# Row passes and value eviction on ScalarE, the value bias folded into the output bias, paired masks, GpSimd planned apart from VectorE's SBUF jobs

**Profile.** The page is one execution under the profiler, slowest core; times in us unless marked ns, Lnnn a source line. Parts: engine busy times, 40 slices in busy tenths (PEclk is TensorE's granted clock), DMA queues, the critical chain, the costliest instruction groups (busy, mean ns, idle before and its releaser), DMA issues.

```text
span 4123.1 us, 57870 instructions
## 1 busy us (share of the span) xinstructions
PE 3656.7 (89%) x21300; PEld 1920.1 (47%) x21300; DVE 3191.6 (77%) x6061; ACT 1916.1 (46%) x3471; POOL 1289.3 (31%) x918
## 2 busy tenths in 40 slices
PE   4899989999888989988899899998988999899966
PEld 2344444544444444454544445444454544445435
DVE  9877877787787778878787777877778788776835
ACT  2454544445444544545455454444545455454531
POOL 5214233242332424224142332423224132331223
PEclk7899999999999999999999999999999999999987
DMA  7141322323232331323323332331313313322010
GB/s 130 27 87 28 63 45 50 58 45 60 43 55 40 63 54 31 63 39 56 58 36 54 51 53 49 54 57 37 63 32 63 58 31 59 50 48 44 22 26 11
DMA packets 158188, 205.51 MB, mean 50 GB/s; under 512 B 44036, under 2 KB 98004, under 8 KB 157908
## 3 DMA queue, kind: packets, MB, share of 16 engines
q1 hardware_dynamic: 157908, 201.82, 28.8%
HBM read 63.78 MB, written 17.89 MB: 20 GB/s over the span
## 4 chain that ended last, share of the span: by engine, by line
PE 52%; DVE 27%; DMA 6%; issue 5%; ACT 4%; POOL 4%; SPq 3%; DVEq 0%; POOLq 0%; ACTq 0%
PE banks L681 8%; PE banks L814 8%; PE banks L704 7%; PE banks L664 7%; PE banks L798 6%; DVE banks L1094 5%; PE banks L791 5%; ACT arena L865 3%; DMA xa<-in_x 3%; PE banks L760 3%; PE banks L807 2%; SPq L552 2%; DMA sums<-oT 2%; PE banks L772 2%; PE banks L729 2%
## 5 line engine op out<-in xcount | busy, mean ns | idle before, releaser
L865 ACT ACTIVATE arena<-banks 128x512 f32<-128x512 f32 (+1 forms) x2432 | 1291.4, 582 | 1175.8 <-PE banks L667 748.5
L1094 DVE CUSTOM_DVE_ANT_0 banks<-banks,mask 128x640 f32<-128x640 f32 (+3 forms) x1024 | 1032.6, 1042 | 65.3 <-PE banks L704 58.1
L664 PE MATMUL banks<-qa,ka 105*128 105x512 bf16 (+3 forms) x3072 | 833.9, 332 | 95.7 <-ACT arena L865 70.8
L704 PE MATMUL banks<-ka,qa 102*128 102x512 bf16 (+3 forms) x3072 | 762.8, 335 | 124.7 <-DVE top L1094 87.4
L681 PE MATMUL banks<-arena,va 128*17 128x512 f32 (+3 forms) x6144 | 648.9, 497 | 20.5 <-ACT arena L865 16.4
L664 PEld LDWEIGHTS banks<-qa,ka 105*128 105x128 bf16 x3072 | 281.0, 98 | 657.0 <-ACT arena L865 370.9
L704 PEld LDWEIGHTS banks<-ka,qa 102*128 102x128 bf16 x3072 | 258.7, 99 | 466.6 <-DVE top L1094 162.1
L999 POOL TENSOR_TENSOR hid<-hid,tm 128x704 f32<-128x704 f32 x128 | 217.3, 1698 | 714.2 <-DVE hid L1068 714.2
L1092 DVE TENSOR_REDUCE top<-banks 128x2 f32<-128x768 f32 (+3 forms) x384 | 381.2, 1039 | 57.0 <-PE banks L709 55.4
L814 PE MATMUL banks<-wdT,hqT 128*128 128x256 f32 x1536 | 371.4, 393 | 2.9 <-ACT hqT L908 2.8
L791 PE MATMUL banks<-wguT,xqT 128*128 128x352 f32 x1024 | 333.7, 472 | 0.7 <-ACT xqT L899 0.7
(11 more groups left out here) (146 smaller groups left out, 4894.1 us busy)
## 6 DMA issues: line engine op xcount, KB each, us to landing
qa<-parts SPq DMA_DIRECT2D x384, 128.0 KB, 4.5
ka<-parts SPq DMA_DIRECT2D x384, 128.0 KB, 5.2
xa<-in_x SPq DMA_DIRECT2D x16, 1024.0 KB, 10.0
rsumT<-rsum_dram SPq DMA_DIRECT2D x64, 256.0 KB
onT<-oT SPq DMA_DIRECT2D x256, 64.0 KB, 4.3
xr<-in_x SPq DMA_DIRECT2D x64, 256.0 KB, 2.7
out_x<-xr SPq DMA_DIRECT2D x64, 256.0 KB, 6.3
ffn_rows<-rows_dram SPq DMA_DIRECT2D x16, 384.0 KB, 7.7
```

Source lines behind the costliest of these rows:

```text
L664: mm = pe.matmul(ps[:, m * w:(m + 1) * w], ka[g][0:KT, h, kt * P:(kt + 1) * P], qa[g][0:KT, h, q0:q0 + w], start=heads < G, stop=heads == ...
L704: mm = pe.matmul(ps[:, at:at + z - a], qa[g][0:KS, h0 + m, qt * P:(qt + 1) * P], ka[g][0:KS, h0 + m, a:z], start=qt > 0, stop=qt == 0 or h ...
L865: nc.scalar.activation(probs[:, s % P_SLOTS, j * heads:(j + 1) * heads, 0:w], ps[:, 0:heads * w].rearrange("p (h q) -> p h q", h=heads), A ...
L1094: nc.vector.tensor_tensor_reduce(out=ps, in0=ps, in1=mask[:, S - w:S], scale=1.0, scalar=MASKED, op0=ALU.add, op1=ALU.max, accum_out=tops) ...
```

**Old kernel.**

| | before |
|---|---|
| median time, us | 4124.66 |
| the profiled execution's own time, us | 4125.13 |
| its span, us | 4123.1 |
| TensorE matmul (PE) busy, us | 3656.7 (89%) |
| VectorE (DVE) busy, us | 3191.6 (77%) |
| ScalarE (ACT) busy, us | 1916.1 (46%) |
| GpSimd (POOL) busy, us | 1289.3 (31%) |
| chain that ended last | PE 52%, DVE 27%, DMA 6%, issue 5%, ACT 4%, POOL 4% |

**Task.**

```python
mod = (silu(c) @ wmod).reshape(16, 6, 1, 256)          # sa, ca, ga, sb, cb, gb
ga, gb = (sign(g) * maximum(abs(g), 0.25) for g in (ga, gb))
h = layernorm(x) * (1 + ca) + sa
Q, K, V = (h @ w.T + b for each), heads of 16
scores = Q @ K.T / 4 + slope[head] * (k_pos - q_pos), causal mask, softmax
x = x + ga * ((attn @ V) @ o_w.T + o_b)
h = layernorm(x) * (1 + cb) + sb
gate, y = fp4_linear(h, w_gate), fp4_linear(h, w_up)    # 256 -> 704
x = x + gb * fp4_linear(silu(gate) * y, w_down)         # 704 -> 256
# fp4_linear rounds both operands: scale = max|block of 16| / 6, grid 0 .. 6
```

**Change tried.**

- The two row passes that multiplied by the reciprocal deviation go to ScalarE: N3 whole, and the first half of LN as the new job LX, with scale and bias per row (`ms` is minus mean times reciprocal deviation, one more small step in `rsqrt`). What is left of LN on VectorE is two operations of 512 columns instead of four of 256.
- ScalarE evicts the values (V), through ring A, without bias. The value bias is sent once through the output projection (BB, BO) and added to the output bias; the softmax weights add up to one.
- Two heads whose score tiles share a bank get their triangle mask from one matmul of 256 columns instead of two of 128.
- In the plan, GpSimd's jobs and VectorE's jobs on SBUF (`APART`) no longer run at the same time; no semaphore is added for that. Costs and lags in the plan are changed, among them those of XA and MUL.

```diff
     RINGS = {"A": ("PE", "ACT"), "D": ("PE", "DVE"), "Q": ("DVE", "POOL")}
+
+    APART = ("LN", "XR", "XQ", "HR", "HQ", "SM", "WQ", "QROW")
     BANKS, AHEAD = 8, {"A": 4, "D": 3, "Q": 2}
...
+                if key[0] == "POOL":
+                    t = max(t, memory["DVE"])
+                elif key[0] == "DVE" and key[1][0] in self.APART:
+                    t = max(t, memory["POOL"])
...
+            if engine == "POOL" or engine == "DVE" and event[0] in self.APART:
+                memory[engine] = free[engine]
...
-            p.add("SP", ("XA", b), 0.7, at, ("POOL", ("SPL", b - 1, 3)), lag=7.0)
+            p.add("SP", ("XA", b), 0.7, at, ("POOL", ("SPL", b - 1, 3)), lag=12.0)
             for h in range(2):
-                p.add("DVE", ("N1", b, h), 2.4, at + 0.05 * L, ("SP", ("XA", b)), ("DVE", ("N3", b - 1, 1)),
+                p.add("DVE", ("N1", b, h), 1.82, at + 0.05 * L, ("SP", ("XA", b)),
                       ("DVE", ("N1", b, 0)) if h else None)
...
             for h in range(2):
-                p.add("DVE", ("N3", b, h), 1.75, at + 0.07 * L + h, ("DVE", ("N2", b)), ("DVE", ("N3", b, 0)) if h else None)
+                p.add("ACT", ("N3", b, h), 1.6, at + 0.07 * L + h, ("DVE", ("N2", b)), ("ACT", ("N3", b, 0)) if h else None)
         for c in range(C):
             for hf in range(2):
-                pe(("TR", b, c, hf), 0.5, at + 0.08 * L + c, ("DVE", ("N3", b, 1)), ("PE", ("V", b - 1, 1)), ring="A", on="ACT", takes_cost=0.8)
+                pe(("TR", b, c, hf), 0.5, at + 0.08 * L + c, ("ACT", ("N3", b, 1)), ("PE", ("V", b - 1, 1)), ring="A", on="ACT", takes_cost=0.8)
...
-               ("ACT", ("T", b - 1, NG - 1, NS - 1, jobs_of(NS - 1) - 1)), ("PE", ("V", b, 0)) if v else None, ring="D", on="DVE",
-               takes_cost=1.75, banks=2, then=(("PE", ("PV", b - 1, NG - 1, NS - 1)),))
+               ("ACT", ("T", b - 1, NG - 1, NS - 1, jobs_of(NS - 1) - 1)), ("PE", ("V", b, 0)) if v else None, ring="A", on="ACT",
+               takes_cost=1.05, banks=2, then=(("PE", ("PV", b - 1, NG - 1, NS - 1)),))
...
-                pe(("S", b, g, j), 0.65 if qt == 0 else heads * (cols(w) + 0.11) if w <= BANK else cols(BANK) + cols(w - BANK), due, last,
+                pe(("S", b, g, j), 0.65 if qt == 0 else heads * cols(w) + 0.11 * (2 if qt == 1 else heads) if w <= BANK else cols(BANK) + cols(w - BANK), due, last,
...
-                   ring="D", on="DVE", takes_cost=(0.2 if w <= BANK else 0.33) + 1.042e-3 * w * heads, banks=-(-heads * tile_pitch(heads, w) // BANK),
+                   ring="D", on="DVE", takes_cost=(0.15 if w <= BANK else 0.23) + 1.042e-3 * w * heads, banks=-(-heads * tile_pitch(heads, w) // BANK),
...
-                    pe(("T", b, g, s, i), 0.63 if heads == G else heads * (cols(w) + (0.1 if s in DIAGONAL else 0.0)) + 0.01, due, last,
+                    pe(("T", b, g, s, i), 0.63 if heads == G else heads * cols(w) + (0.11 if s in DIAGONAL else 0.01), due, last,
...
-            p.add("POOL", ("MUL", b, g // 2), 2.4, due + 10.0, *((("SP", (k, b, n)) for n in (g - 1, g) for k in ("NUM", "RBC"))))
+            p.add("POOL", ("MUL", b, g // 2), 2.4, due + 10.0, *((("SP", (k, b, n)) for n in (g - 1, g) for k in ("NUM", "RBC"))), lag=8.0)
...
+        p.add("DVE", ("BB", 0), 0.4, 30.0)
+        pe(("BO", 0), 0.95, 40.0, ("DVE", ("BB", 0)), ring="D", on="DVE", takes_cost=0.45)
...
-               ring="D", on="DVE", takes_cost=2.0, then=(("POOL", ("FOLD", b, r)), ("DVE", ("LN", b - 1, NPAIR - 1))))
...
+               ring="D", on="DVE", takes_cost=1.76, then=(("POOL", ("FOLD", b, r)), ("DVE", ("LN", b - 1, NPAIR - 1))))
+        p.add("DVE", ("LR", b), 2.5, at + 6.0, *(("DVE", ("O", b, r)) for r in range(NPAIR)))
...
-            p.add("DVE", ("LN", b, r), 2.6, due, ("DVE", ("LR", b)), ("ACT", ("WT", 0, GU // 2)), ("ACT", ("WD", 0, C - 1, 1)), ("SP", ("FROW", b)), ("PE", ("XT", *pair(-2))),
+            p.add("ACT", ("LX", b, r), 0.8, due - 2, ("DVE", ("LR", b)), ("ACT", ("WT", 0, GU // 2)), ("ACT", ("WD", 0, C - 1, 1)), ("PE", ("XT", *pair(-2))),
                   ("DVE", ("HQ", *tile(2 * r - 3))))
+            p.add("DVE", ("LN", b, r), 1.4, due, ("ACT", ("LX", b, r)), ("SP", ("FROW", b)))
...
                         for m in range(heads):
                             h = j * heads + m
                             mm = pe.matmul(ps[:, m * w:(m + 1) * w], ka[g][0:KT, h, kt * P:(kt + 1) * P], qa[g][0:KT, h, q0:q0 + w],
-                                           start=heads < G, stop=heads == G or s not in DIAGONAL, skip_group_check=True)
-                            if s in DIAGONAL and heads < G:
-                                mm = pe.matmul(ps[:, m * w:m * w + P], identb[:, :], maskT[:, :], start=False, stop=True,
-                                               skip_group_check=True)
+                                           start=heads < G and m == 0, stop=heads == G or s not in DIAGONAL, skip_group_check=True)
+                        if s in DIAGONAL and heads < G:
+                            mm = pe.matmul(ps[:, 0:heads * w].rearrange("p (h q) -> p h q", h=heads)[:, :, 0:P], identb[:, :],
+                                           maskT[:, :].unsqueeze(1).broadcast_to((P, heads, P)), start=False, stop=True,
+                                           skip_group_check=True)
...
+                        paired = 2 if qt == 1 else 1
                         for m in range(heads):
                             for a in range(0, w, BANK):
                                 z = min(w, a + BANK)
                                 at = m * tile_pitch(heads, w) + a
                                 mm = pe.matmul(ps[:, at:at + z - a], qa[g][0:KS, h0 + m, qt * P:(qt + 1) * P],
-                                               ka[g][0:KS, h0 + m, a:z], start=qt > 0, stop=qt == 0 or heads == 1,
+                                               ka[g][0:KS, h0 + m, a:z], start=qt > 0 and m % paired == 0,
+                                               stop=qt == 0 or heads == 1, skip_group_check=True)
+                            if heads > 1 and qt > 0 and m % paired == paired - 1:
+                                at = (m + 1 - paired) * tile_pitch(heads, w)
+                                mm = pe.matmul(ps[:, at:at + paired * w].rearrange("p (h k) -> p h k", h=paired)[:, :, w - P:w], identb[:, :],
+                                               triangle.unsqueeze(1).broadcast_to((P, paired, P)), start=False, stop=True,
                                                skip_group_check=True)
-                            if heads > 1 and qt > 0:
-                                at = m * tile_pitch(heads, w) + w - P
-                                mm = pe.matmul(ps[:, at:at + P], identb[:, :], triangle, start=False, stop=True, skip_group_check=True)
                         mm.then_inc(d_full, 1)
...
+                    elif kind == "BO":
+                        ps = open_banks(e)
+                        pe.wait_ge(bv_ready, 1)
+                        for c in range(C):
+                            mm = pe.matmul(ps[:, 0:D], delta[0][:, c * P:(c + 1) * P], woT[:, c, :], start=(c == 0), stop=(c == C - 1))
                         mm.then_inc(d_full, 1)
...
+                    if kind == "N3":
+                        act.wait_ge(row_scales[0], b + 1)
+                        for t in range(4 * e[2], 4 * e[2] + 4):
+                            ins = nc.scalar.activation(xa[:, t, :], xa[:, t, :], ACT.Identity, bias=ms[0][:, t:t + 1],
+                                                       scale=rs[0][:, t:t + 1])
+                        ins.then_inc(xn_ready, 1)
+                        continue
+                    if kind == "LX":
+                        r = e[2]
+                        act.wait_ge(row_scales[1], b + 1)
+                        if b or r >= 2:
+                            act.wait_ge(a_full, in_a["XT", b, r - 2] if r >= 2 else in_a["XT", b - 1, r + 2])
+                        for j in range(2):
+                            t = 2 * r + j
+                            ins = nc.scalar.activation(xb[r % 2][:, j * D:(j + 1) * D], xr[:, t, :], ACT.Identity,
+                                                       bias=ms[1][:, t:t + 1], scale=rs[1][:, t:t + 1])
+                        ins.then_inc(rows_scaled, 1)
+                        continue
...
+                    if kind == "V":
+                        t = 4 * e[2]
+                        if b:
+                            act.wait_ge(pv_done, b * NG * NS)
+                        act.wait_ge(a_full, full)
+                        nc.scalar.copy(va[:, t:t + 4, :, 0:HD], ps.rearrange("p (t h w) -> p t h w", t=4, h=H)).then_inc(a_free, 1)
...
+                nc.vector.scalar_tensor_tensor(out=ms[k][:, :], in0=mv[k][:, :, 0], scalar=-1.0, in1=y,
+                                               op0=ALU.mult, op1=ALU.mult).then_inc(row_scales[k], 1)
...
-                    elif kind == "N3":
```

(70 more changed lines are left out.)

17 lines of the change are left out of this document (8 added, 9 removed).

**Estimate beforehand.** TensorE was taken to bound the kernel, with 466 us idle. Masks 40, projection order 50 and other idle time 70, less 20 of new ScalarE waits, made 140 us less: 3985 us, range 3870 to 4080.

**Outcome.** The kernel now needs 2.5% less time.

The changed kernel takes 4017.86 us (median of four runs, 4016.47 to 4025.1) against 4123.6 for the kernel before on the same chip: ratio 0.9748, 95% interval 0.973 to 0.9766, so 106 us less. 3985 had been forecast, range 3870 to 4080.

What follows compares the result with a forecast made beforehand.

Steps and rivals of the forecast that it cites:

- the order around the output projection: TensorE stands 104.9 us ahead of the output projection; a longer planned lag for the normalised outputs gives 50 us.
- VectorE's busy time: VectorE loses 260 us of 3191.6 over the kernel, 16 us a batch; none of it is TensorE time.
- The work taken off VectorE: From TensorE's other idle time 70 us less: the freed VectorE less the waiting that keeping GpSimd apart brings.
- new waits in ScalarE's stream: ScalarE gains about 130 us in the stream that frees the score banks; 20 us of new waits expected there.
- The paired masks: 384 pairs of triangle matmuls become 384 of twice the width: 0.1 us a pair, 40 us in all.
- Keeping GpSimd apart: VectorE's jobs kept apart from GpSimd: perhaps 30 us less VectorE time; its waiting is taken off the 70 us term.
- The way to the other side: Quantising waits for GpSimd, ScalarE's extra passes hold up scores: 4 us more a batch, 4150 us; slower 0.09.

**Why the prediction was right, and where its terms were wrong.**

**The main cause is the order around the output projection.** It had been said that TensorE stands for 104.9 us ahead of this projection, because the order is wrong there, and that a longer planned lag for the multiplication on GpSimd that feeds it would give 50 us back. The direction and the mechanism were right, the size was too small. The kernel before with that lag of 8 us and nothing else took 3992.0 us instead of 4124.5, 132 us less, and the changed kernel without it took 4076.75 instead of 4017.86, so inside the change the lag is worth 59. With the lag alone the wait fell from 104.9 to 18.8 us; what is left is a single wait, ahead of the last sequence's projection. The 50 us counted only a part of the wait and left out the clock behind it: after a stand of 5.97 us it was at its lower level (0.51 granted, 1.2 GHz), and the 32 matmuls took 9.39 us against 7.17 at a granted clock of 1.00 (over the kernel the mean of one fell from 465 to 389 ns). Of the 123.5 us between the two spans, 86.1 are this wait, 22.3 are TensorE's busy time, and 15.1 are idle time elsewhere. Inside the change the lag takes away 62.6 us of the wait ahead of the projection, but 73.4 us of a new wait come up in that order, ahead of the scores of 384 columns; its source is told under VectorE's busy time.

**The work taken off VectorE.** 70 us had been counted for it and the rule on GpSimd together, less 20 us of new waits in ScalarE's stream, so 50. Added to the lag alone, the moves gained 24 us (3968.0 against 3992.0), with that loss contained. VectorE was freed of 218 us of busy time by them (2957.9 against 3176.4). TensorE's idle time put down to VectorE, summed over its matmul groups, fell by only 46 us, from 170 to 124, and that put down to ScalarE rose from 108 to 123. Within the whole change no gain of the moves shows: with row passes and values left on VectorE and all else changed, the kernel took 4005.3 us, 13 less.

**VectorE's busy time** had been forecast to fall by 260 us, and it fell by 181. The moved work was sized rightly (218 us on the lag alone, where 230 had been counted without the rule). What came against it is `rsqrt`, a chain of nine operations of 8 columns that makes the reciprocal deviations: its loop took 115 us instead of 48, because in 13 sequences it ran beside GpSimd's splitting of the queries and keys and was held by it. Each time it took 6.93 us instead of 1.78, and TensorE stood behind it for 5.62 us, 73 us in all. The prediction had no such wait. The rule doesn't prevent it, since this job isn't among those kept apart: without the rule the loop took 115 us too. No run keeps this job apart, so what that would gain is open.

**The paired masks.** 40 us had been forecast, at 0.1 us a pair. This term was mis-sized: in an unchanged order they gave 10.1 us of TensorE's busy time and 6 us of the kernel's, within the noise. A mask of 128 columns is listed with 221 ns and one of 256 with 273, so a pair saves 169 ns of listed time, but only 26 ns of busy time: most of the listed time lies under that of the neighbours.

**Keeping GpSimd apart.** It had been counted as 30 us less of VectorE's time, with the waits it brings taken off. On lag and moves, with the old planned costs, it cost 51 us (4018.7 against 3968.0) and took 17 us off VectorE's busy time: TensorE then waited 98.5 us ahead of the transposes of `hid` instead of 31.5. In the changed kernel taking the rule out cost 72 us (4089.45), more than taking the lag out, with one of the operations on `hid` at 1153 ns instead of 971. But the same operation took 971 ns without the rule in the kernel with lag and moves and the old planned costs, and 1155 ns with the rule in the changed kernel without its lag. So its length goes with the whole order and doesn't show what the rule is worth. The difference between the two cases is the paired masks and the new costs and lags in the plan: without the rule these cost 121 us (4089.45 against 3968.0), with it nothing (4017.86 against 4018.73). That costs measured under the rule are too short without it would explain this, but it was not tested one cost at a time; neither was the longer lag for the load of the inputs.

**The way to the other side** that had been named, quantising jobs that wait for GpSimd in the plan and scores held up by ScalarE, was met in its size where the rule was added to lag and moves (51 us), and it took back less than the lag gave. In its mechanism it was met in part: of the wait ahead of the transposes of `hid`, what is put down to GpSimd stayed (28.2 and 25.0 us), and what is put down to ScalarE's exponentials grew from 2.1 to 43.0.

**What had been left out altogether** is that a new cost in the plan reshuffles every engine. The same instructions in two orders took 3986.1 and 4018.8 us. One such cost is known to be wrong: the splitting of the maxima is planned with 0.9 us, its four operations take 670 + 434 + 271 + 323 ns = 1.7 us, and TensorE waited 48.9 us ahead of the transpose that follows. With 1.5 us in the plan again the kernel took 3998.5, 19 us less, and that wait fell to 18.4; but the order changed with it, and the stand behind `rsqrt` moved to another group of scores (63.2 us there), so the 19 us can't be put down to this wait. So the forecast of 140 us came near the measured 106 by luck, with errors that cancel: the lag alone was worth more than twice its term, the masks next to nothing, and the rest of the plan's changes took back what lag and moves together had gained (157 us) down to 106. Since an order alone moves 33 us, single differences of 10 to 25 us here can't be put down to the work they change; the lag's 132 and 59 us, with its wait gone and back again, can.

**What to carry to other kernels.**

In a kernel whose engines run a planned order, look first for an engine that stands ahead of one job once per round, and compare when the operand lands with when the plan thought it would; a lag that is too short costs the wait, and here it also cost the matmuls behind it at the lower clock. After the change look again for a wait that comes once per round: here the one of some 5.7 us had gone, and one of 5.6 us had come in another place. Measure a change to the work with the order held fixed, and a change of the planned costs on its own: otherwise the effect of the order hides the effect of the work. A matmul's listed duration isn't what its removal gives back (here 26 of 169 ns).

**What the runs showed of the hardware.**

Small operations of VectorE were held until a GpSimd operation ended. The timeline of the changed kernel in the `rsqrt` of the residual, which isn't among the jobs kept apart, and TensorE's next matmul behind it; then the window of TensorE's stand and the 4 us after it:

```profile
1767.53 2.12 POOL L1009 TENSOR_TENSOR xa<-xa,parts 128x1024 f32<-128x1024 f32 x1
1767.69 1.98 DVE L1079 TENSOR_TENSOR tn<-rs 128x8 f32<-128x8 f32 x1
1769.70 0.17 DVE L1080 SCALAR_TENSOR_TENSOR tn<-tn,ve 128x8 f32<-128x8 f32 x1
...
1770.87 2.12 POOL L1013 TENSOR_TENSOR parts<-xa,parts 128x1024 bf16<-128x1024 f32 x1
1771.03 1.98 DVE L1080 SCALAR_TENSOR_TENSOR tn<-tn,ve 128x8 f32<-128x8 f32 x1
...
1773.33 2.08 DVE L1140 TENSOR_REDUCE top<-banks 128x4 f32<-128x1024 f32 x2
...
1774.61 0.50 PE L718 MATMUL banks<-ka,qa 102*128 102x384 bf16 x1 [5.62 <-DVE top L1140]
```

```profile
1768.99:1774.60 5.61, 0.00 (x0) 0.00 (x0) 5.40 (x9) 1.15 (x3) 3.83 (x3) 0.83 0.00 0
1774.60:1778.60 4.00, 3.99 (x15) 0.97 (x16) 1.77 (x2) 2.91 (x7) 0.00 (x0) 0.50 0.00 0
```

An operation of 8 columns that starts alone takes 0.17 us; one that starts 0.16 us behind a GpSimd operation of 2.12 us takes 1.98, and both end together. The Trainium skill, in "SBUF — State Buffer", section "Who interferes with whom", says that a VectorE instruction with two inputs in SBUF contends with a GpSimd instruction that reads SBUF, and that the later one is blocked in full; the trace agrees, 1.98 against 0.17 us. An operation of 0.17 us can lose over ten times its own length in this way, so a chain of short ones is a poor neighbour for long GpSimd operations: of the nine in this loop four were held, and the loop took 6.93 us instead of 1.78. The reduction that empties the next banks comes behind it in VectorE's order, and TensorE stands for 5.62 us until one is free. The same is seen in 13 of the 16 sequences; over the kernel the three lines of the loop take 115 us, against 48 before.

The granted clock was at its lower level (1.2 GHz) behind two stands of TensorE. Behind the 5.97 us ahead of the projection in the kernel before, 0.51 was granted in the 4 us from 2046 and 1.00 in the next 4; behind the 5.61 us shown here, 0.50 was granted in the 4 us that followed.
